# Layer norm, attention and a quantized feed-forward layer: later row statistics, other staging of the quantized operands, and P transposed by DMA

**Profiler page.** The page is one execution under the profiler, slowest core; times in us unless marked ns, Lnnn a source line. Parts: engine busy times, 40 slices in busy tenths (PEclk is TensorE's granted clock), DMA queues, the critical chain, the costliest instruction groups (busy, mean ns, idle before and its releaser), DMA issues.

```text
span 1514.8 us, 18543 instructions; the slowest of 8 cores (1490.9 to 1514.8 us)
## 1 busy us (share of the span) xinstructions
PE 1405.0 (93%) x6830; PEld 671.5 (44%) x6945; DVE 633.4 (42%) x822; ACT 541.2 (36%) x603; POOL 147.4 (10%) x136
## 2 busy tenths in 40 slices
PE   4998999999997597999697899999999999999998
PEld 2343444454543243444343454554455444444443
DVE  0044875676753334676363424323422111052333
ACT  0144773445556614765120220310032100243333
POOL 3000001011010106435330000000000000000000
PEclk9999999999998898999899999999999999999999
DMA  9997788988975739789659924785467998469642
GB/s 187 166 218 194 210 230 231 273 275 253 272 222 187 261 103 312 242 288 315 213 185 295 319 101 158 227 255 195 172 214 231 325 326 294 153 171 322 237 159 84
DMA packets 94680, 343.82 MB, mean 227 GB/s; under 512 B 7776, under 2 KB 49024, under 8 KB 69376
## 3 DMA queue, kind: packets, MB, share of 16 engines
q1 hardware_dynamic: 33552, 248.72, 51.6%
q0 software_dynamic: 13888, 56.14, 14.5%
q10 hardware_dynamic: 47152, 37.77, 8.0%
HBM read 269.75 MB, written 78.66 MB: 230 GB/s over the span
## 4 chain that ended last, share of the span: by engine, by line
PE 76%; DMA 14%; ACT 4%; DVE 3%; issue 2%; POOL 0%; ACTq 0%; DVEq 0%; SPq 0%; POOLq 0%
PE pspool L477 15%; PE pspool L424 14%; PE pspool L448 14%; PE pspool L332 11%; PE pspool L352 11%; PE pspool L376 9%; DMA ny_d<-NYS 5%; DMA WK<-wk 3%; DMA xn_d<-XN 2%; DMA NK<-nk_d 1%; ACT NKS L557 1%; ACT XN L523 1%; PE pspool L399 1%; DMA FR<-fker 1%; DMA QBo<-q_d 1%
## 5 line engine op out<-in xcount | busy, mean ns | idle before, releaser
L352 PE MATMUL pspool<-XC,M 128*128 128x512 bf16 x1002 | 227.6, 383 | 1.2
L477 PE MATMUL pspool<-WV,PXB 128*128 128x512 bf16 x1003 | 220.1, 379 | 2.0 <-ACT PXS L658 0.9
L332 PE MATMUL pspool<-WK,WQ 128*128 128x512 bf16 x878 | 194.5, 381 | 9.0 <-ACT M L534 8.0
L424 PE MATMUL pspool<-KR,QBe 128*128 128x512 bf16 (+1 forms) x909 | 189.5, 368 | 1.9 <-DMA KR<-xcT_d 0.9
L477 PEld LDWEIGHTS pspool<-WV,PXB 128*128 128x128 bf16 x1024 | 100.1, 98 | 121.9 <-issue 1.3
L352 PEld LDWEIGHTS pspool<-XC,M 128*128 128x128 bf16 x1024 | 101.1, 99 | 117.4 <-issue 5.5
L448 PE MATMUL pspool<-PTb,XR 128*128 128x512 bf16 (+3 forms) x752 | 146.2, 352 | 0.7
L332 PEld LDWEIGHTS pspool<-WK,WQ 128*128 128x128 bf16 x896 | 87.9, 98 | 115.2 <-issue 11.1
L424 PEld LDWEIGHTS pspool<-KR,QBe 128*128 128x128 bf16 x928 | 90.7, 98 | 100.3 <-issue 1.3
L638 ACT ACTIVATE PB<-SRall,TMP,SQ 128x1024 bf16<-128x1024 f32 (+3 forms) x40 | 44.4, 1109 | 203.7 <-DVE TMP L880 190.8
L658 ACT ACTIVATE PXS<-pspool 128x512 bf16<-128x512 f32 x64 | 38.1, 595 | 208.7 <-PE pspool L448 179.6
(11 more groups left out here) (123 smaller groups left out, 1410.4 us busy)
## 6 DMA issues: line engine op xcount, KB each, us to landing
KR<-xcT_d SPq DMA_DIRECT2D x20, 2048.0 KB, 12.1
RG<-xo SPq DMA_DIRECT2D x16, 1024.0 KB, 8.4
xn_d<-XN ACTq DMA_DIRECT2D x32, 512.0 KB, 10.0
RG<-xoT SPq DMA_DIRECT2D x16, 1024.0 KB, 8.7
FR<-fker SPq DMA_DIRECT2D x16, 1024.0 KB, 13.3
RG<-xe SPq DMA_DIRECT2D x16, 1024.0 KB, 7.9
RG<-xeT SPq DMA_DIRECT2D x16, 1024.0 KB, 14.1
WS<-wv SPq DMA_DIRECT2D x16, 1024.0 KB, 16.4
```

The costliest lines, as they stand in the source:

```text
L332: i = p.matmul(bank(b), w, WK[:, h, c, 512 * n:512 * n + 512], start=(c == 0), stop=(c == 15))
L352: i = p.matmul(bank(b), Mt[k // 8][:, k % 8, c, :], XC[n % 2][:, c, :], start=(c == 0), stop=(c == 15))
L424: i = p.matmul(o, QB[g][:, c, 128 * t:128 * t + 128], mv, start=(c == 0), stop=(c == 15))
L477: j = p.matmul(bank(x % 8), PXB[g % 2][:, c, 128 * t:128 * t + 128], WV[:, k, c, :], start=(c == 0), stop=(c == 15))
```

**Old kernel.**

| what | value |
|---|---|
| measured time, median of 3 | 1514.73 us |
| the profiled execution | 1516.35 us, its span 1514.8 us |
| spans of the eight cores | 1490.9 to 1514.8 us |
| TensorE busy (matmul) | 1405.0 us, 93% of the span |
| VectorE / ScalarE / GpSimd busy | 633.4 / 541.2 / 147.4 us |
| mean granted clock, slowest core | 0.975 |
| TensorE in the chain that ended last | 76%, DMA 14%, ScalarE 4%, VectorE 3% |
| px(0), 860 to 885 us | TensorE 17.86 us busy, DMA share 0.51 |
| px(1), 957 to 1009 us | TensorE 50.76 us busy, DMA share 0.81 |
| px(2), 1108 to 1170 us | TensorE 61.58 us busy, ScalarE 22.20, VectorE 15.02, DMA share 0.71 |
| px(3), 1170 to 1289 us | TensorE 117.53 us busy, DMA share 0.97 |

**Reference program.**

```python
B, S, E = 4, 4096, 2048          # A = F = 2048
xn = layernorm(x)                # over E, no weights
K, Q, V = xn @ Wk.T, xn @ Wq.T, xn @ Wv.T
P = softmax(causal(Q @ K.T / sqrt(2048)))
attn = round((P @ V) * 10000) / 10000
xq = fake_quant(xn, 8 bits, per row)
kq = fake_quant(kernel, 8 bits, per column)
y = relu(xq @ kq + fake_quant(bias))
out = x + attn + fake_quant(y, 8 bits, per row)
```

**Change tried.** It has these parts. (1) The 16 row statistics of the own rows run at units 22, 24, ..., 52 of M instead of 18 to 24 and 29 to 51. (2) The second half of each early load of weights has a semaphore of its own. (3) The int8 copies of x use four staging buffers NXS instead of two, the last two outside the memory of XN; the bias is loaded later; the buffers of the last blocks of the feed-forward weight are assigned otherwise, and the loads of quantized weight and x for the feed-forward product are issued at other places of GpSimd's program. (4) The copy of the other rows' means (MUO) is made by ScalarE one row tile earlier. (5) P is no longer transposed by TensorE and evicted by VectorE: ScalarE's queue issues a DMA transpose of each piece from PB straight into PT (one or two for each piece, 44 in all). (6) VectorE instead of ScalarE evicts the units of px, and the casts of Wv are spread between these evictions. The store of a px unit stays on ScalarE's queue.

```diff
--- before.py
+++ after.py
@@ -45,6 +45,21 @@
+def piece_parts(g, t, j):
+
+    sl = piece_slots(g, t, j)
+    if sl == [0, 2]:
+        return [(0, 2, 2)]
+    if len(sl) == 6:
+        return [(0, 1, 4), (4, 2, 2)]
+    return [(0, 1, len(sl))]
...
@@ -93,12 +108,15 @@
 for _m in range(12):
     ITEMS += [('nat', 20 + _m), ('xo', _m)]
 ITEMS += [('xo', m) for m in range(12, 16)]
-SQ_AT = [18, 20, 22, 24] + [29 + 2 * t for t in range(12)]
+SQ_AT = [22 + 2 * t for t in range(16)]
 WV_AFTER = [('X', 2, 2), ('X', 2, 4), ('X', 2, 5), ('X', 2, 7), ('X', 3, 0)] + \
     [('X', 3, h) for h in (2, 2, 3, 3, 4, 4, 5, 6, 7, 7, 7)]
+
+WV_CAST = {(2, 4): (0,), (2, 8): (1,), (2, 11): (2,), (2, 14): (3,), (3, 1): (4,), (3, 4): (5, 6), (3, 6): (7, 8),
+           (3, 8): (9, 10), (3, 10): (11,), (3, 12): (12,), (3, 14): (13, 14), (3, 15): (15,)}
 WV_BUF = [2, 2, 2, 2, 2, 0, 1, 2, 0, 1, 2, 0, 1, 2, 0, 1]
 
-FB = [2, 3, 0, 1] * 3 + [2, 1, 3, 1]
+FB = [2, 3, 0, 1] * 3 + [2, 3, 1, 2]
 IT_IX = {it: n for n, it in enumerate(ITEMS)}
 
 
...
@@ -182,7 +200,7 @@
         WQ0 = at("WQ0", 128, [16, 512], BF16)
         WQ = [None] + [at(f"WQ{i + 1}", o, [2, 16, 256], BF16) for i, o in enumerate((144, 32, 48))]
         XC = [at("XC0", 48, [16, 512], BF16), at("XC1", 128, [16, 512], BF16)]
-        NXS = [at(f"NXS{i}", 192 + 2 * i, [4, 512], I8) for i in range(2)]
+        NXS = [at(f"NXS{i}", o, [4, 512], I8) for i, o in enumerate((192, 194, 120, 122))]
         NKS = [at(f"NKS{i}", 200 + 2 * i, [16, 128], I8) for i in range(2)]
         QO = at("QO", 144, [8, 512], BF16)
         SKB = at("SKB", 112, [E])
...
@@ -307,7 +326,9 @@
                     elif c == 2:
                         p.wait_ge(s_c0d, 2)
                     elif c % 4 == 0:
-                        p.wait_ge(s_w0[c // 4], 48)
+                        p.wait_ge(s_w0[c // 4], 32)
+                    elif c % 4 == 2:
+                        p.wait_ge(s_w0b[c // 4], 16)
                     for t in range(4):
                         for n in range(2):
                             i = p.matmul(bank(2 * t + n), WQ0[:, c, 128 * t:128 * t + 128],
...
@@ -378,27 +399,11 @@
                     j.then_inc(s_f, 1)
                     if i % 4 == 0 and k == (1 if i == 0 else 3):
                         spread_other_mu(n)
-                    if k == 1 and i == 13:
+                    if k == 3 and i == 14:
                         p.wait_ge(s_rc, 1)
                         p.wait_ge(s_muo, 4)
                         p.transpose(bank(7)[0:32, 0:128], RC, identf).then_inc(s_rt, 1)
 
-
-                def transpose_piece(g, q):
-                    t, j = pieces(g)[q]
-                    x = P_BASE[g] + q
-                    p.wait_ge(s_ex, x + 1)
-                    if x >= 2:
-                        p.wait_ge(s_te, x - 1)
-                    else:
-                        p.wait_ge(s_u, 64)
-                    if x == 0:
-                        p.wait_ge(s_idb, 16)
-                    w = len(piece_slots(g, t, j))
-                    for m in range(w):
-                        i = p.transpose(psBf[:, 1024 * (4 + x % 2) + 128 * m:1024 * (4 + x % 2) + 128 * m + 128],
-                                        PB[x % 4][:, 128 * m:128 * m + 128], identb)
-                    i.then_inc(s_tp, 1)
 
                 def scores(g):
                     p.wait_ge(s_ql[g], 16)
...
@@ -448,9 +452,6 @@
                             i = p.matmul(bank(b)[:, 128 * t:512], xr[:, k, 128 * (u % 2):128 * (u % 2) + 128],
                                          PT[g % 2][:, k, 128 * t:512], start=(m == 0), stop=(m == len(slots) - 1))
                         i.then_inc(s_px, 1)
-                        if g < 3:
-                            for q in range(pieces_due(g + 1, u), pieces_due(g + 1, u + 1)):
-                                transpose_piece(g + 1, q)
 
                 scores(0)
                 scores(1)
...
@@ -602,15 +603,7 @@
                 for i in range(17):
                     if 1 <= i <= 12:
                         row_norm(20 + i - 1)
-                    if i < 16 and i % 4 == 1:
-                        n = i // 4
-                        a.wait_ge(s_mob, n + 1)
-                        if n >= 2:
-                            a.wait_ge(s_xo, 4 * (n - 1))
-                        if n == 0:
-                            a.wait_ge(s_q, 64)
-                        a.activation(MUO[n % 2], bank(7), AF.Copy).then_inc(s_muo, 1)
-                    if i == 14:
+                    if i == 15:
                         a.wait_ge(s_xst[1], 256)
                         a.wait_ge(s_rt, 1)
                         a.activation(RT[0:32, :], bank(7)[0:32, 0:128], AF.Copy).then_inc(s_rtc, 1)
@@ -622,6 +615,14 @@
                         ny_store(i - 2)
                     if i < 12:
                         row_sums(20 + i)
+                    if i < 16 and i % 4 == 0:
+                        n = i // 4
+                        a.wait_ge(s_mob, n + 1)
+                        if n >= 2:
+                            a.wait_ge(s_xo, 4 * (n - 1))
+                        if n == 0:
+                            a.wait_ge(s_q, 64)
+                        a.activation(MUO[n % 2], bank(7), AF.Copy).then_inc(s_muo, 1)
                 ny_store(15)
 
 
...
@@ -633,10 +634,23 @@
                     if j == 0:
                         a.wait_ge(s_nb, i + 1)
                     if x >= 4:
-                        a.wait_ge(s_tp, x - 3)
+                        n = sum(len(piece_parts(h, tt, jj)) for h in range(g + 1) for r, (tt, jj) in enumerate(pieces(h))
+                                if (P_BASE[h] + r) % 4 == x % 4 and P_BASE[h] + r < x)
+                        a.wait_ge(s_pt[x % 4], 16 * n)
                     o = 256 * sr_off(g, t) + 1024 * j
                     a.activation(PB[x % 4][:, 0:w], SRall[:, o:o + w], AF.Exp, bias=TMP[:, 28 + t:29 + t],
                                  scale=SQ[:, i:i + 1], accum_out=LP[:, i, j:j + 1]).then_inc(s_ex, 1)
+                    a.wait_ge(s_ex, x + 1)
+                    if g == 1 and q == 0:
+                        for b in range(2):
+                            a.wait_ge(s_nyst[b], 128)
+                            a.wait_ge(s_xos[b], 256)
+                    m = 0
+                    for first, step, n in piece_parts(g, t, j):
+                        k = 8 * j + first
+                        a.dma_start_transpose(out=PT[g % 2][:, k:k + step * (n - 1) + 1:step, 128 * t:128 * t + 128],
+                                              in_=PB[x % 4][:, 128 * m:128 * m + 128 * n]).then_inc(s_pt[x % 4], 16)
+                        m += n
 
                 for q in range(4):
                     exp_piece(0, q)
...
@@ -649,13 +663,6 @@
                             for q in range(done, need):
                                 exp_piece(g + 1, q)
                             done = need
-                        a.wait_ge(s_px, x + 1)
-                        if x >= 4:
-                            a.wait_ge(s_pst[x % 4], 16 * (x // 4))
-                        else:
-                            a.wait_ge(s_xst[0], 256)
-                            a.wait_ge(s_xst[1], 256)
-                        a.activation(PXS[x % 4], bank(6 + x % 2), AF.Copy).then_inc(s_pe, 1)
                         a.wait_ge(s_pe, x + 1)
                         a.dma_start(out=pxT_d[g][:, u, :], in_=PXS[x % 4]).then_inc(s_pst[x % 4], 16)
 
...
@@ -768,8 +775,10 @@
                         v.wait_ge(s_nxst[z % 2], 16 * (z // 2))
                     else:
                         v.wait_ge(s_xst[0], 128)
+                    if z == 4:
+                        v.wait_ge(s_m, 64)
                     v.wait_ge(s_xm, z + 1)
-                    v.tensor_tensor(NXS[z % 2], x, al, op=ALU.mult).then_inc(s_nx, 1)
+                    v.tensor_tensor(NXS[z % 2 + (2 if z >= 4 else 0)], x, al, op=ALU.mult).then_inc(s_nx, 1)
 
                 v.memset(EPS, 1e-5).then_inc(s_cst, 1)
                 v.memset(CMAG, MAGIC).then_inc(s_cst, 1)
...
@@ -853,30 +862,13 @@
 
                 v.wait_ge(s_msk, 16)
 
-                def pt_evict(g, q):
-                    t, j = pieces(g)[q]
-                    x = P_BASE[g] + q
-                    sl = piece_slots(g, t, j)
-                    src = psBf[:, 1024 * (4 + x % 2):1024 * (4 + x % 2) + 128 * len(sl)].rearrange("p (k e) -> p k e", e=128)
-                    dst = PT[g % 2][:, 8 * j:8 * j + 8, 128 * t:128 * t + 128]
-                    v.wait_ge(s_tp, x + 1)
-                    if g == 1 and q == 0:
-                        for j in range(2):
-                            v.wait_ge(s_nyst[j], 128)
-                            v.wait_ge(s_xos[j], 256)
-                    if sl == [0, 2]:
-                        v.tensor_copy(dst[:, 0:4:2, :], src).then_inc(s_te, 1)
-                    elif len(sl) == 6:
-                        v.tensor_copy(dst[:, 0:4, :], src[:, 0:4, :]).then_inc(s_dv, one())
```

(78 more changed lines are left out.)

**Predicted.** The prediction took TensorE as the bound, with 76% of the chain that ended last. Its terms, 7 + 14 + 18 + 17 + 5 - 12 = 49, gave 1514.7 - 49 = 1466 us, range 1436 to 1512.

**Effect.** New time over old: 1.0285, so slower.

The changed kernel takes 1555.0 us (median) where the kernel before takes 1513.6 us: a ratio of 1.0285, 95% interval 1.0243 to 1.0327, so it is slower by 2.9%. 1466 us had been forecast.

What follows compares the result with a forecast made beforehand.

Steps and rivals of the forecast that it cites:

- the charge for the DMA transposes: ScalarE's exponentials, transposes and px stores in order, four buffers: a loss of 10 us in px(0), 2 for later groups.
- The way to a slower kernel that the prediction named: px(1), px(2): at 7 us or more per transposed 1024-column piece, TensorE waits 82 us more, near 1548 us; slower 0.11.
- The 17 us for TensorE's transposes: TensorE loses 272 transposes, worth 20 us at most by their time in px(2); 17 us taken as gain.
- The 5 us for evictions by VectorE: In px, evictions by VectorE remove most of the 7.3 us wait for ScalarE: a gain of 5 us.
- M 7: In M, later statistics let the first normalized rows' store meet emptier DMA queues: 7 of 8.0 us eviction waits gained.
- Q 14: In Q, other buffers and staging of x save 14 of TensorE's 16.3 us wait for the weight's column maxima.
- feed-forward 18: At the feed-forward product, earlier-issued instructions cut waits for MUO, NXB1b and NK, together 29.6 us: 18 taken.
- 52 + 62 us: The time there is beside px(1) and px(2) for their 12 and 16 transposed pieces.
- 49 us to lose: The whole kernel's forecast gain, the sum of all terms: 49 us, from 1514.7 to 1466 us.

Runs made afterwards that it cites:

- these parts alone: Parts 1 to 4 of the change on the kernel before, with P still transposed by TensorE and px evicted by ScalarE: 1468.4 us against 1504.9, 0.9754.

**Why the prediction was wrong.**

The prediction: 1466 us, range 1436 to 1512. Measured: 1555.0 us against 1513.6, slower by 2.9%. Ratios below are to the kernel before on the same chip. P is made in pieces of up to 1024 columns, 40 in all; px(0) to px(3) are the stages that multiply the transposed P of a group of query rows by xn, and while one runs, ScalarE makes the pieces of the next group.

**The main cause is the transposing by DMA.** With the 44 DMA transposes of P replaced by plain copies of the same bytes, in the same 256-byte packets on the same queue, the kernel took 1494.3 us against 1510.0 on its chip (0.9893 of before), where with the transposes it takes 1.0285 of before. The two intervals (0.982 to 0.9965, 1.0243 to 1.0327) are far apart: 3.9% of the time, some 59 us, hang on that form of the DMA alone. Two things are seen with it. The issue of a transpose held ScalarE's program for a median of 1.5 to 1.7 us and up to 20.4 us, that of a copy 0.6 us and up to 5.1 us on the core shown (up to 15.1 us on another); all 44 together held it for 177.8 us against 36.0 us (over the eight cores 128 to 180 against 28 to 55). And beside the transposes the DMA engines moved less: in px(2) they were busy 96% of the time at 204 GB/s, with copies 90% at 290 GB/s, and the loads of XR in it landed after 14.5 us in the median, with copies after 8.7. The late issue delayed the px stores and the exponentials behind it; VectorE waited 112.8 us for stores (51.5 with copies), and TensorE 62.1 us for VectorE (28.3 with copies). How the loss divides between the slow issue and the slowed DMA engines was not separated.

**The step that failed is the charge for the DMA transposes.** The sum gave them 12 us: 10 beside px(0), where 8 pieces have only 25 us, and 2 for the later groups. Against it stood 17 us saved on TensorE, so that transposing by DMA was to gain 5 us. Measured between the kernel in which TensorE transposes and VectorE evicts (0.9809 of before) and the changed kernel (1.0285), it lost 4.8%, some 72 us. px(0) did grow by about 7 us; the large losses are in the later groups, where px(1) grew from 50.8 to 79.6 us and px(2) from 79.1 to 110.4. No row of the profile before priced such a DMA, and the 2 us for the later groups had no source.

**The way to a slower kernel that the prediction named met the time, not the mechanism.** It said: 7 us or more for a piece, one after another, with TensorE waiting 82 us more for them: 1548 us. The time was 1555.0 us, and the prediction's 84 and 112 us for the 12 and 16 pieces of px(1) and px(2) are near the measured 79.6 and 110.4. But TensorE waited only 5.7 us for a transposed piece; it waited for VectorE, which waited for stores behind the slow issues. And only 9 and 12 pieces were issued within these two stages, the others earlier, beside the scores. The nearness is in part luck. A transpose landed after 9.4 us (median; up to 49.7), but with four buffers PB several could be under way at once, so this is not the price of a piece. A slower kernel had been given a chance of 11%.

The Trainium skill, "DMA: Bandwidth & Descriptors", section "Latency and other measured facts", gives an effective 261 GB/s for DMA transposes with a non-contiguous middle dimension. An estimate from that figure is 1.0 us for the data of a piece of 256 KB. The trace shows more from issue to landing: its fastest transpose, of whatever size, landed after 2.4 us.

**The 17 us for TensorE's transposes were a real item on the wrong side of the account.** They vanished from TensorE's program, but in px(1) and px(2) TensorE was busy 133.7 us instead of 128.2, as it idled between units and was then granted 0.81 and 0.88 of the full clock instead of 1.00. With TensorE transposing and VectorE evicting the kernel took 1477.8 us; with plain copies of up to 2,048 bytes in a row in place of those transposes 1479.1 on another chip (0.981 and 0.979). Even without the cost of transposing, taking them from TensorE gains nothing that these runs can show.

**The 5 us for evictions by VectorE came with the other sign.** With TensorE transposing, the kernel in which VectorE evicts px took 1477.8 us, 9.4 us more than the one in which ScalarE does (1468.4 us, same chip). px waits 8.2 us for VectorE, where it waited 6.4 for ScalarE: a VectorE that also evicts transposed pieces waits for the same stores (7.15 us in one place). The rest of the 9 us is not traced.

**The first half was right: 39 us forecast, 37 measured.** The forecast was for the stages ahead of the scores (M 7, Q 14, feed-forward 18). On the slowest cores the scores began 52.3 us earlier: M gave 12.1 us (first matmul of Q at 246.5 instead of 258.6), Q 18.6 more, the feed-forward product 21.6. The waits for the weight's column maxima, MUO and NXB1b vanished. A part of the gain was not in the sum: up to the scores TensorE was busy 690.5 us instead of 698.0, at a mean granted clock of 0.99 instead of 0.96. With these parts alone the kernel took 1468.4 us against 1504.9, so 37 us remain at the end: scores(0) and scores(1) now wait 17.6 us for loads of keys and of Q (9.6 before), and the scores begin 37 to 57 us earlier core by core, by the same core's profile before. That the end came so near the forecast is in part luck, as a larger gain and a loss in the scores, neither in the sum, offset each other.

**What stays open.** Why a transpose is slow beside loads is not shown. Shorter packets of the loads of XR changed little (1543.5 us, 1.0218), and moving the px stores to GpSimd made the kernel slower (1616.7 us; the transposes landed after 28.0 us in the median). The Trainium skill, "DMA: Bandwidth & Descriptors", section "Queues, rings and completion order", says that a DMA engine takes packets from its queues in turn. No run here shows that by itself; it would slow any small packets beside large ones. With copies in rows of 2,048 bytes instead of 256 the kernel took 15 us less, which fits; with the loads of XR cut to packets of 512 bytes the transposes landed after 8.7 us instead of 9.4, where less than half had been expected from it. It is not what separates transposes from copies, which have the same data packets. Transposes on SyncE's queue, behind the loads instead of beside them, were not tried.

**What to carry to other kernels.**

When a change puts a kind of DMA on the path that the profile before has no row of, treat its price as unknown in the range, and work out at what price per piece the result turns: here, with 28 pieces in 52 + 62 us and 49 us to lose, the sum turned at some 5.8 us a piece ((49 + 52 + 62) / 28), and nothing known before the run said that a piece would stay under it. To find whether a DMA's form, its packets or its queue is at fault, replace it by a plain copy of the same bytes to the same places; the output is then wrong, but the order of work stays and the difference is the form's price, here 59 us. Where an engine issues slow DMAs, look at what stands behind them in its program: here it was stores that free buffers for the critical path. Moving such stores away need not help: here, on GpSimd's queue, they made the kernel slower (1616.7 us instead of 1555.0).

**What the runs showed of the hardware that was not expected.**

- Issuing one DMA transpose (128x1024 bf16 or less) held ScalarE's program for at least 1.2 us and up to 20 us; issuing a plain copy of the same took 0.6 us in the median, and up to 15.1 us on one core.
- Beside the transposes, packets of ordinary loads took up to 13.2 us (12,288 bytes), beside plain copies at most 2.3 us, on the slowest core; the median was 460 ns in both.
- With the px stores on GpSimd's queue the transposes landed later (28.0 us in the median instead of 9.4, on the slowest cores), though fewer DMAs shared their queue.
